# Reading out the turned states of a selective scan: one tile in four by ScalarE and TensorE, or all four by VectorE

## The chip, the cores and the metric

The kernel runs on one core of one Trainium2 chip. The metric is the device time of one execution in microseconds. The kernel before takes 4747.85 us (median of 3 runs, 4745.96 to 4754.6).

## The reference, cut to what matters

A block of a network over 8 sequences of 1024 tokens of width 256, in fp32. Each sequence passes through two selective scans (Mamba, one forward and one over the flipped sequence; inner width 512, 16 states), and then through an attention part with 16 weighted experts.

```python
def step(h, ins):
    dt_t, u_t, B_t, C_t = ins
    h = jnp.exp(dt_t[..., None] * A) * h + (dt_t * u_t)[..., None] * B_t[:, None, :]
    y_t = jnp.einsum('bdn,bn->bd', h, C_t)
    return (h, y_t)
...
y = jnp.moveaxis(ys, 0, 1) + u * Dp
y = y * jax.nn.silu(z)
return jnp.einsum('bld,ed->ble', y, Wout)
...
x = x + ga * _L0_attn_ref(h, ...)        # y_fwd + y_bwd of two such scans
x = x + gb * _L0_ffn_ref(h, ...)         # softmax-gated experts around a causal attention
```

The change touches how `y_t` is formed: for each token the 16 states `h` are weighed by `C_t` and summed, and `u * Dp` is added.

## The kernel before

**Tiling.** One sequence (a "batch") is four units: two halves of 512 tokens of the forward scan and two of the backward one. A unit has 16 steps, one for each state n, and a step has 4 blocks j of 128 channels. So a batch has 256 slots, and a slot is one scan over 128 channels by 512 tokens.

**The pipeline of a slot.** ScalarE makes the decay `dec` in one of two PSUM banks (L1333). GpSimd makes the input `binp` in a ring of four (L1483). VectorE runs the scan into `hst` (L1726). When the four scans of a step are there, TensorE turns one tile of 128 tokens per slot from `hst` into a bank of `hT` by four transposes (L1094), so that tokens lie on partitions, where C is a scalar per partition. Then the tile is read out, weighed by C:

- tiles t = 0, 1, 2 of a step (`FWD`): VectorE adds `hT * C` to `acc` in one instruction (L1706);
- tile t = 3 (`BACK`): ScalarE writes `hT * C` to `wgt` (L1301, the function `weigh`), and TensorE turns it back and adds it in the PSUM bank `ysum` (L1102, the function `back`). `Y0` (L982) begins this sum with `u * D`, and `YE` on ScalarE (L1291) brings it to `ybuf` at the end of the unit.

`acc` begins with `u * D` by the stage `W` (L934 on TensorE, L1193 on ScalarE). At the end of a unit, `yT` turns the three tiles of `acc` (L990), VectorE gates each with `sz` (L1557; for t = 3 it reads `ybuf`), and `yo` multiplies by `Wout` (L998).

**PSUM.** Eight banks: two `hT` (`HRING`), two `dec`, three `side` for everything else, one `ysum`.

**The order.** Each engine walks over the 256 slots of a batch. In a slot it first does its part of the scan's pipeline (the function `core`) and then the pieces that a written table (`TABLE`) gives for this slot and engine: 64 rows of 4 slots. Pieces belong to the batch in work, to the next one (+, its preparation) or to the one before (-, its experts and attention). In the table `q` is a product with the experts' weights (L1027, gathered by VectorE at L1653), `S`, `PT`, `PV`, `OT`, `FO` the attention of a tile of 128 tokens, `sl` and `zs` the two large Silu of a unit on ScalarE (L1187, L1231; between two loads of activation tables), `D` and `sp` the softplus. The turn is 4 slots behind the scan (`TURN`), the read-out 5 (`READ`). A turn waits for the four scans of its step and for the read-out that last used its bank of `hT`; a decay waits for the scan that last used its bank of `dec`. The last batch's experts and attention follow the last slot (the epilogue), where the pieces go round all banks but `ysum`.

Of the kernel before, what the change touches and what calls it, by code (L numbers as in the profile page):

```python
# [18 lines left out]
P = 128  # L19
# [24 lines left out]
HRING = 2  # L44
# [7 lines left out]
BACK = (3,)  # L52
FWD = (0, 1, 2)
GRING = 2
BLAG = 2
# [15 lines left out]
def banks_of(stage, k):  # L71
# [53 lines left out]
24| q.31- / U:3.1 /  / Xa:2 X:2
25| W:2.0 W:2.1 D:2.0 / q.32- / q.33- / yo:0.2
26| D:2.1 / q.34- /  / q.35-
27| D:2.2 Z:1.0 / q.36- /  / q.37- q.38-
28| q.39- / D:2.3 / q.40- / W:2.2
29| Z:1.1 / q.41- / q.42- / q.43-  # L130
30| q.44- C:2 /  / q.45- / q.46- yo:0.3
31| W:2.3 q.47- / Z:1.2 /  / q.48-
32|  / q.49- Z:1.3 q.50- q.51- / q.52- q.53- / yT:1.0
33| q.54- q.55- /  / yT:1.1 yo:1.0 / Y0:2
34| q.56- / Va:3.0 yT:1.2 / V:3.0 /
35| q.57- / q.58- yo:1.1 / q.59- / q.60-
36| q.61- / q.62- q.63- / a_T.0- a_T.1- a_T.2- a_T.3- / S.0-
37| PT.0- PV.0- Z:2.0 / OT.0- / S.1- FOa.0- / FO.0-
38| PT.1- Va:3.1 / PV.1- /  / V:3.1 S.2-
39| OT.1- / U:3.2 / U:3.3 / FOa.1-  # L140
40|  / FO.1- PT.2- / PV.2- / S.3-
41| Va:3.2 V:3.2 / OT.2- /  / Va:3.3 V:3.3
42|  / FOa.2- /  / FO.2- PT.3- Xa:3 PV.3- X:3
43| S.4- D:3.0 /  / OT.3- D:3.1 / D:3.2
44| yo:1.2 /  / FOa.3- /
45| FO.3- PT.4- /  / D:3.3 / PV.4- S.5-
46| Z:2.1 / OT.4- W:3.0 / FOa.4- / FO.4- W:3.1
47|  / Z:2.2 PT.5- /  / W:3.2
# [72 lines left out]
55| Z:3.1 /  / Z:3.2 Z:3.3 /
56| p_xn.0+ / p_T.0+ / p_T.1+ / p_xn.1+
57| p_T.2+ p_T.3+ / U:0.0+ /  / U:0.1+
58|  / zs:3 /  / V:0.0+
59|  / U:0.2+ / V:0.1+ U:0.3+ /
60|  /  / V:0.2+ / V:0.3+ sl:0+
61|  / U:1.0+ X:0+ /  / D:0.0+
62| sp:0.0+ / D:0.1+ / sp:0.1+ / D:0.2+
63| W:0.0+ / sp:0.2+ /  / D:0.3+ U:1.1+ sp:0.3+
POOL  # L230
 0| ad:0.3 dm:0.3 /  /  / yo:2.3-
 1|  /  /  / yo:3.0-
# [46 lines left out]
48|  /  / M.5- / yo:1.3
49|  / dg:0.3+ /  /  # L280
50| FO.4- /  /  / M.6-
51| FO.5- /  /  / FO.6-
52|  / M.7- /  / FO.7-
53|  /  / yo:2.0 /
54|  / yo:2.1 / p_pw+ /
55| p_h.0+ p_h.1+ / p_h.2+ p_h.3+ / p_pw2.0+ /
56|  / p_pw2.1+ /  / p_base.0+
57|  /  /  /
58|  /  /  /
59|  /  / p_base.1+ /  # L290
60| yo:2.2 / p_base.2+ /  /
61| dg:0.4+ / p_base.3+ /  /
62|  /  / ad:0.0+ dm:0.0+ /
63| ad:0.1+ /  / dm:0.1+ ad:0.2+ dm:0.2+ /
DVE
 0| yo:2.3- /  /  / yT:3.0-
 1|  / yT:3.1- yo:3.0- yT:3.2- / yT:3.3- yo:3.1- / yo:3.2-
 2| yo:3.3- / l_st- /  /
 3|  /  /  /
# [60 lines left out]
SP  # L360
 0| bs:0 /  / p_base.2 / p_base.3
# [1415 lines left out]
```

## Time and profile before

| | us |
|---|---|
| median of 3 runs | 4747.85 |
| the profiled execution | 4755.82 |
| its span | 4753.7 |
| TensorE busy | 4200.6 (88%) |
| VectorE busy | 4198.5 (88%) |
| GpSimd busy | 3518.3 (74%) |
| ScalarE busy | 2956.8 (62%) |
| granted TensorE clock, mean | 0.952 |

The busy time of an engine is the time in which at least one of its instructions ran, so instructions that overlap are not counted twice. The mean time of one instruction, in a row of a group, is from its own start to its own end. The idle time of a group is what the engine stood still just before its instructions, with what ended it.

### The profile page before, as it was taken

What the parts mean: (1) busy time and instruction counts of PE and PEld (TensorE: products, weight loads), DVE (VectorE), ACT (ScalarE), POOL (GpSimd) and SP (SyncE); (2) the same over time, 40 slices, a digit from 0 to 9 for tenths busy, and PEclk for the clock granted to TensorE, in tenths of its full rate; (3) what the DMA queues carried; (4) which work ended last, traced back from release to release, by engine and by line L of the source; (5) the groups of instructions that cost most, each with busy time, mean ns of one, the idle gap of its engine ahead of it and who ended that gap; (6) DMA issues with size and microseconds to landing.
All of it is one profiled execution on the core that took longest, in us unless ns stands there. A gap on an engine that the chain in (4) does not pass through costs nothing. (4 is left out here: it accounts for less than half of the span.)

```text
span 4753.7 us, 72552 instructions
## 1 busy us (share of the span) xinstructions
PE 4200.6 (88%) x22704; PEld 3120.2 (66%) x22704; DVE 4198.5 (88%) x5952; ACT 2956.8 (62%) x5136; POOL 3518.3 (74%) x2977
## 2 busy tenths in 40 slices
PE   5787789998899988998999988999899998899878
PEld 2554566775677757776677756677567775677677
DVE  2898899998999889998899889999899988998963
ACT  4665666577665676666766666657766567656621
POOL 4777887689776797768876788768877679776821
PEclk7898899999999999999999999999999999999979
DMA  2111111111111111111111112111111111111110
GB/s 77 36 45 37 59 51 44 60 41 60 47 48 55 55 51 40 59 45 55 51 52 47 49 51 60 43 60 43 56 50 50 54 55 51 40 54 49 48 33 27
DMA packets 149157, 236.35 MB, mean 50 GB/s; under 512 B 19592, under 2 KB 70792, under 8 KB 147376
## 3 DMA queue, kind: packets, MB, share of 16 engines
q10 hardware_dynamic: 73728, 134.25, 9.3%
q1 hardware_dynamic: 75056, 97.47, 6.4%
q8 instruction: 192, 3.15, 0.3%
q14 instruction: 181, 1.48, 0.1%
HBM read 205.40 MB, written 26.26 MB: 49 GB/s over the span
## 5 line engine op out<-in xcount | busy, mean ns | idle before, releaser
L1483 POOL TENSOR_TENSOR binp<-dub,brow 128x512 f32<-128x512 f32 x2048 | 2576.8, 1275 | 669.6 <-DVE hst L1726 661.8
L1333 ACT ACTIVATE dec<-dtb,aneg 128x512 f32<-128x512 f32 x2048 | 1402.7, 689 | 1031.4 <-DVE hst L1726 989.2
L1094 PE MATMUL hT<-ident,hst 128*128 128x128 f32 x8192 | 1279.5, 285 | 310.7 <-DVE acc L1706 277.4
L1094 PEld LDWEIGHTS hT<-ident,hst 128*128 128x128 f32 x8192 | 978.6, 146 | 796.7 <-DVE hst L1726 413.5
L1726 DVE TENSOR_TENSOR_SCAN hst<-dec,binp 128x512 f32<-128x512 f32 x1024 | 1230.3, 1212 | 161.8 <-POOL binp L1483 100.5
L1726 DVE TENSOR_TENSOR_SCAN hst<-dec,carry,binp 128x512 f32<-128x512 f32 x1024 | 1291.9, 1272 | 80.3 <-ACT dec L1333 65.8
L1706 DVE SCALAR_TENSOR_TENSOR acc<-hT,ct,acc 128x512 f32<-128x512 f32 x1536 | 1116.2, 727 | 64.9 <-PE hT L1094 64.0
L1027 PE MATMUL side<-wexp,h2T 128*128 128x192 f32 x3800 | 705.5, 332 | 35.1 <-ACT us L1182 20.8
L1027 PEld LDWEIGHTS side<-wexp,h2T 128*128 128x128 f32 x3800 | 621.0, 193 | 70.2 <-DVE bufh L1653 24.0
L916 PE MATMUL side<-upad,cdiag 128*128 128x512 f32 x1024 | 482.3, 600 | 0.0
L1301 ACT ACTIVATE wgt<-hT,ct 128x512 f32<-128x512 f32 x512 | 344.1, 672 | 38.1 <-PE hT L1094 37.7
L1653 DVE SCALAR_TENSOR_TENSOR bufh<-side,rw,bufh 128x192 f32<-128x192 f32 x890 | 322.1, 406 | 21.5 <-PE side L1027 21.5
L1102 PE MATMUL ysum<-ident,wgt 128*128 128x128 f32 x2048 | 324.4, 283 | 0.3 <-ACT wgt L1301 0.3
L916 PEld LDWEIGHTS side<-upad,cdiag 128*128 128x128 f32 x1024 | 181.7, 192 | 158.8 <-issue 158.2
L971 PE MATMUL side<-xnT,win 128*128 128x512 f32 x512 | 267.2, 648 | 7.3 <-ACT sz L1227 4.8
L910 PE MATMUL side<-xnT,win 128*128 128x512 f32 x512 | 249.6, 614 | 10.0 <-ACT xnT L1167 8.7
L1102 PEld LDWEIGHTS ysum<-ident,wgt 128*128 128x128 f32 x2048 | 254.9, 147 | 0.6 <-ACT wgt L1301 0.6
L998 PE MATMUL side<-wout,yg 128*128 128x256 f32 x992 | 243.7, 391 | 0.8 <-DVE yg L1557 0.5
L998 PEld LDWEIGHTS side<-wout,yg 128*128 128x128 f32 x992 | 187.6, 198 | 23.4 <-issue 0.7
L1427 POOL TENSOR_TENSOR dtb<-dtb,dub 128x512 f32<-128x512 f32 x128 | 162.9, 1273 | 38.5 <-ACT dtb L1222 38.5
L1463 POOL TENSOR_TENSOR bufh<-attn,rw 128x1024 f32<-128x1024 f32 x56 | 106.5, 1901 | 106.6 <-DVE attn L1686 105.7
L1432 POOL TENSOR_TENSOR dub<-dtb,us 128x512 f32<-128x512 f32 x128 | 163.1, 1275 | 2.6
(240 smaller groups left out, 4691.6 us busy)
## 6 DMA issues: line engine op xcount, KB each, us to landing
brow<-b_scratch ACTq DMA_DIRECT2D x512, 256.0 KB, 3.2
wexp<-in_wqkv SPq DMA_DIRECT2D x64, 384.0 KB, 3.7
hyt<-partial_scratch SPq DMA_DIRECT2D x128, 128.0 KB, 2.3
bufx<-in_x SPq DMA_DIRECT2D x8, 1024.0 KB, 5.9
partial_scratch<-bufx SPq DMA_DIRECT2D x8, 1024.0 KB, 5.4
partial_scratch<-hyt SPq DMA_DIRECT2D x64, 128.0 KB, 1.8
wexp<-in_wo SPq DMA_DIRECT2D x8, 1024.0 KB, 5.0
out<-ft SPq DMA_DIRECT2D x64, 128.0 KB, 1.7
```

Source lines behind the costliest of these rows:

```text
L916: mm = pe.matmul(bk[0][:], cdiag[:, j, k, :], upad[:, j % 2, k:k + UL], start=(k == 0), stop=(k == NTAP - 1))
L971: mm = pe.matmul(bk[0][:], win[back][:, k, DI + j * P:DI + (j + 1) * P], xnT[:, k, lo:lo + UL], start=(k == 0), stop=(k == KD - 1))
L998: mm = pe.matmul(bk[0][:, 0:D], yg[:, k % 2, j, :], wout[s // 2][:, j, :], start=(j == 0), stop=(j == J - 1))
L1027: mm = pe.matmul(bk[0][:, h * QW:(h + 1) * QW], h2T[:, k, t * P:(t + 1) * P], wq[:, g % 2, k, e * QW:(e + 1) * QW], start=(k == 0), stop=( ...
L1094: mm = pe.transpose(hT[hbank(q)][:, j * P:(j + 1) * P], hst[:, i % 2, j, t * P:(t + 1) * P], ident[:])
L1102: mm = pe.matmul(ysum[n][:, j * P:(j + 1) * P], wgt[:, (len(BACK) * i + n) % GRING, j * P:(j + 1) * P], ident[:], is_transpose=True, start ...
L1301: act.activation(wgt[:, g % GRING, :], hT[hbank(q)][:], ACT.Copy, scale=ct[:, s % 2, q % J, i % NS:i % NS + 1]).then_inc(s_wgt, 1)
L1333: act.activation(dec[r % DRING][:], dtb[:, s % 2, j, :], ACT.Exp, scale=aneg[s // 2][:, j, n:n + 1]).then_inc(s_dec, 1)
L1483: pool.tensor_tensor(binp[:, r % RING, :], dub[:, s % 2, j, :], brow[:, i % BROWS, :], ALU.mult)\
L1653: ins = dve.scalar_tensor_tensor(v, src, w, v, ALU.mult, ALU.add)
L1706: dve.scalar_tensor_tensor(v, hT[hbank(q)][:], ct[:, s % 2, t, n:n + 1], v, ALU.mult, ALU.add)\
L1726: dve.tensor_tensor_scan(hst[:, i % 2, j, :], dec[r % DRING][:], binp[:, r % RING, :], first, ALU.mult, ALU.add).then_inc(s_scan, 1)
```

## The change

No tile is in `BACK` any more, and `BACK`, `FWD`, `weigh`, `back`, `Y0`, `YE`, `wgt`, `ybuf` and `ysum` are gone. VectorE reads out all four tiles of a step; `W`, `acc` and `yT` have four tiles. The bank of `ysum` becomes a third bank of `hT` (`HRING` 3). The tables of the order are others.

```diff
-HRING = 2
+HRING = 3
-BACK = (3,)
-FWD = (0, 1, 2)
-GRING = 2
-BLAG = 2
...
 TABLE = """
 PE
...
-33| q.54- q.55- /  / yT:1.1 yo:1.0 / Y0:2
+33| q.54- q.55- / yT:1.0 yT:1.1 / q.56- q.57- / q.58- yo:1.0
...
-        acc = sb("acc", [P, 2, len(FWD), DI])
-        wgt = sb("wgt", [P, GRING, DI])
-        ybuf = sb("ybuf", [P, len(BACK), DI])
+        acc = sb("acc", [P, 2, UT, DI])
...
-        ysum = [ctx.enter_context(nc.psum_tensor(f"ysum{i}", [P, 512], F32)) for i in range(len(BACK))]
...
             def W(b, s, j, bk, tn, seg):
-                for n, t in enumerate(FWD):
-                    mm = pe.matmul(bk[0][:, n * P:(n + 1) * P], us[:, j, t * P:(t + 1) * P], ddiag[:, j, :],
+                for t in range(UT):
+                    mm = pe.matmul(bk[0][:, t * P:(t + 1) * P], us[:, j, t * P:(t + 1) * P], ddiag[:, j, :],
...
             def turn(b, q):
                 i, t = q // J, q % J
                 need(pe, s_scan, done(b, SLOTS, J * i + J - 1))
-                need(pe, *read_of(b, held_by(q)))
+                need(pe, s_acc, reads_before(b, q))
...
-            def weigh(b, q):
-                act.wait_ge(s_turn, done(b, SLOTS, q))
-                need(act, s_back, done(b, len(BACK) * STEPS, g - GRING))
-                act.activation(wgt[:, g % GRING, :], hT[hbank(q)][:], ACT.Copy,
-                               scale=ct[:, s % 2, q % J, i % NS:i % NS + 1]).then_inc(s_wgt, 1)
...
             def core(b, r, seg):            # VectorE
-                if (r - READ) % J in FWD and not (seg == "first" and r < READ):
+                if not (seg == "first" and r < READ):
                     read_out(b, r - READ)
```

On VectorE, where the second unit of a batch ends and the third begins, before the change. `hT0` and `hT1` are the two banks of turned states, `dec0` and `dec1` those of the decay; the L1726 rows are scans, the L1706 rows read-outs, the L1653 rows pieces `q`.

```order
L1706 SCALAR_TENSOR_TENSOR acc<-hT0,ct,acc 128x512
L1726 SCALAR_TENSOR_TENSOR hst<-dec0,binp 128x512
L1726 SCALAR_TENSOR_TENSOR hst<-dec1,binp 128x512
L1706 SCALAR_TENSOR_TENSOR acc<-hT0,ct,acc 128x512
L1653 SCALAR_TENSOR_TENSOR bufh<-side0,rw,bufh 128x192 x2
L1726 SCALAR_TENSOR_TENSOR hst<-dec0,binp 128x512
L1706 SCALAR_TENSOR_TENSOR acc<-hT1,ct,acc 128x512
```

The same place after the change (scans are L1650 there, read-outs L1630, `q` L1578).

```order
L1630 SCALAR_TENSOR_TENSOR acc<-hT2,ct,acc 128x512
L1650 SCALAR_TENSOR_TENSOR hst<-dec0,binp 128x512
L1630 SCALAR_TENSOR_TENSOR acc<-hT0,ct,acc 128x512
L1578 SCALAR_TENSOR_TENSOR bufh<-side0,rw,bufh 128x192 x2
L1578 SCALAR_TENSOR_TENSOR bufh<-side1,rw,bufh 128x192 x2
L1650 SCALAR_TENSOR_TENSOR hst<-dec1,binp 128x512
L1630 SCALAR_TENSOR_TENSOR acc<-hT1,ct,acc 128x512
```

Two scans that stood next to each other now have a read-out between them, and the read-outs go round three banks.

On ScalarE, around the large Silu (`us<-us`) that stands in the second unit of a batch, before the change: a weighing stands between decays.

```order
L1182 ACTIVATE us<-side,vecs 128x512
L1333 ACTIVATE dec<-dtb,aneg 128x512 x2
L1301 ACTIVATE wgt<-hT,ct 128x512
L1333 ACTIVATE dec<-dtb,aneg 128x512
L1187 ACT_TABLE_LOAD
L1187 ACTIVATE us<-us 128x2048
L1188 ACT_TABLE_LOAD
L1333 ACTIVATE dec<-dtb,aneg 128x512
```

The same Silu after the change (decays are L1262).

```order
L1262 ACTIVATE dec<-dtb,aneg 128x512
L1133 ACTIVATE us<-side,vecs 128x512
L1262 ACTIVATE dec<-dtb,aneg 128x512
L1138 ACT_TABLE_LOAD
L1138 ACTIVATE us<-us 128x2048
L1139 ACT_TABLE_LOAD
L1262 ACTIVATE dec<-dtb,aneg 128x512 x2
```

The weighing is gone; the Silu with its two table loads still stands whole between two decays.

On TensorE, around the product that makes the experts' logits (L1016), before the change.

```order
L1094 MATMUL hT<-ident,hst 128x128 x4
L1016 MATMUL side<-simn,h2T 128x16 x16
L1094 MATMUL hT<-ident,hst 128x128 x4
L1102 MATMUL ysum<-ident,wgt 128x128 x4
L910 MATMUL side<-xnT,win 128x512 x2
L916 MATMUL side<-upad,cdiag 128x512 x2
```

The same product after the change (L989; turns are L1067).

```order
L1067 MATMUL hT<-ident,hst 128x128 x8
L989 MATMUL side<-simn,h2T 128x16 x16
L901 MATMUL side<-upad,cdiag 128x512 x4
L1067 MATMUL hT<-ident,hst 128x128 x4
L956 MATMUL side<-xnT,win 128x512 x2
```

The four transposes into `ysum`, once in every four slots, are gone.

## Rows read from the trace of the kernel before

**Rows 1.** Engines over the span: busy us, share, instructions.

```profile
PE 4200.6 (88%) x22704; PEld 3120.2 (66%) x22704; DVE 4198.5 (88%) x5952; ACT 2956.8 (62%) x5136; POOL 3518.3 (74%) x2977
```

**Rows 2.** Busy time of PE, PEld, DVE, ACT, POOL by batch (first, second, last, sum of eight).

```profile
99.20:606.60 507.40, 397.37 (x1849) 258.72 (x1850) 442.69 (x500) 334.26 (x557) 401.67 (x337) 0.87 0.15 44
606.60:1172.10 565.50, 511.80 (x2838) 382.40 (x2837) 521.74 (x740) 368.26 (x642) 441.10 (x373) 0.98 0.17 51
...
4004.40:4550.00 545.60, 490.06 (x2733) 377.98 (x2731) 513.84 (x708) 337.45 (x577) 403.85 (x333) 0.94 0.15 47
sum 4450.80, PE 3966.64 PEld 2937.18 DVE 4090.41 ACT 2881.71 POOL 3452.98; mean PE 495.83 PEld 367.15 DVE 511.30 ACT 360.21 POOL 431.62
```

**Rows 3.** Groups by line: busy, mean ns of one, idle before.

```profile
L1706 DVE SCALAR_TENSOR_TENSOR acc<-hT,ct,acc 128x512 f32<-128x512 f32 x1536 | 1116.2, 727 | 64.9 <-PE hT L1094 64.0
...
L1301 ACT ACTIVATE wgt<-hT,ct 128x512 f32<-128x512 f32 x512 | 344.1, 672 | 38.1 <-PE hT L1094 37.7
...
L1557 DVE TENSOR_TENSOR yg<-side,sz 128x512 f32<-128x512 f32 x96 | 65.2, 680 | 17.3 <-issue 9.0 <-PE side L990 8.2
...
L1557 DVE TENSOR_TENSOR yg<-ybuf,sz 128x512 f32<-128x512 f32 x32 | 33.3, 1042 | 1.5 <-PE hT L998 0.8 <-PE side L998 0.7
```

**Rows 4.** VectorE in order of time: start, us, instruction.

```profile
1304.59 0.73 DVE L1706 SCALAR_TENSOR_TENSOR acc<-hT,ct,acc 128x512 f32<-128x512 f32 x1
1305.23 1.21 DVE L1726 TENSOR_TENSOR_SCAN hst<-dec,binp 128x512 f32<-128x512 f32 x1
1306.36 0.73 DVE L1706 SCALAR_TENSOR_TENSOR acc<-hT,ct,acc 128x512 f32<-128x512 f32 x1
```

**Rows 5.** What VectorE waited for in the third batch: us, times, longest.

```profile
DVE hst L1726 <- ACT dec L1333: 12.1, 15, 1.3
DVE acc L1706 <- PE hT L1094: 7.2, 8, 2.5
DVE hst L1726 <- POOL binp L1483: 6.3, 9, 1.5
DVE hst L1726 <- PE hT L1094: 3.7, 6, 1.4
DVE stx L1498 <- POOL bufh L754: 2.9, 1, 2.9
```

**Rows 6.** The same, in the first batch.

```profile
DVE hst L1726 <- POOL binp L1483: 62.4, 3, 59.6
DVE hst L1726 <- ACT dec L1333: 27.8, 17, 4.2
DVE acc L1706 <- PE hT L1094: 17.8, 14, 2.5
DVE hst L1726 <- PE hT L1094: 9.5, 9, 2.4
```

**Rows 7.** Busy time by unit in the third batch, columns as in Rows 2.

```profile
1172.10:1316.00 143.90, 126.35 (x708) 95.89 (x707) 134.51 (x201) 90.20 (x175) 115.39 (x99) 0.96 0.14 47
1316.00:1449.40 133.40, 125.09 (x712) 97.44 (x711) 130.49 (x180) 80.96 (x128) 96.62 (x79) 0.99 0.17 54
1449.40:1595.80 146.40, 141.03 (x780) 107.24 (x778) 130.20 (x191) 93.13 (x166) 103.03 (x85) 0.97 0.14 45
1595.80:1741.40 145.60, 124.08 (x647) 86.14 (x646) 127.08 (x173) 104.28 (x176) 126.28 (x113) 0.95 0.19 57
```

**Rows 8.** In order of time, around a large Silu: start, us, idle before.

```profile
1381.68 1.28 ACT L1187 ACT_TABLE_LOAD   x1
...
1382.97 1.91 ACT L1187 ACTIVATE us<-us 128x2048 f32<-128x2048 f32 x1
1384.90 1.28 ACT L1188 ACT_TABLE_LOAD   x1
...
1386.92 1.28 DVE L1726 TENSOR_TENSOR_SCAN hst<-dec,carry,binp 128x512 f32<-128x512 f32 x1 [1.03 <-ACT dec L1333]
```

**Rows 9.** Instructions on `ysum`, third batch: PE, PEld, ACT busy.

```profile
1172.10:1741.40 569.30, 44.12 (x288) 35.13 (x288) 2.39 (x4) 0.97 0.16 51
```

More of the change, by code:

```diff
@@ new lines @@
+ 8| Xa:1 X:1 / W:1.0 D:1.0 /  / q.1-
+ 9| D:1.1 /  / q.2- / q.3- U:2.0
+10| q.4- / q.5- /  / q.6-
+11| q.7- / W:1.1 D:1.2 /  / q.8-
+12| Z:0.3 / q.9- / q.10- /
+13|  /  / W:1.2 / D:1.3 q.11-
+14| q.12- / q.13- / q.14- / q.15- W:1.3
+15| q.16- q.17- / q.18- /  / Va:2.0
+16| C:1 /  / q.19- V:2.0 / U:2.1
+17| yT:0.0 /  / q.20- Va:2.1 /
+18| V:2.1 / q.21- /  / q.22- yo:0.0
+19|  /  / U:2.2 q.23- / U:2.3
+20|  / q.24- / q.25- / q.26-
+21|  / q.27- / yT:0.1 Va:2.2 / V:2.2 Va:2.3
+22|  / V:2.3 / q.28- / yT:0.2
@@ new lines @@
+47|  / Z:2.2 / D:3.3 / OT.5-
+48| W:3.2 / FOa.5- FO.5- / PT.6- /
+49| W:3.3 / PV.6- Z:2.3 / OT.6- /
+50| S.7- / FOa.6- FO.6- PT.7- /  / PV.7-
+51|  /  / OT.7- / yT:2.0 FOa.7- FO.7- yT:2.1
+52|  / yo:2.0 /  /
+53|  / yT:2.2 yo:2.1 Z:3.0 / yT:2.3 /
+54|  /  / Z:3.1 / Z:3.2 Z:3.3
+55| p_T.0+ p_T.1+ /  /  / yo:2.2
+56|  /  / p_T.2+ p_T.3+ / U:0.0+ U:0.1+
+57| Va:0.0+ / V:0.0+ /  / U:0.2+ Va:0.1+
+58| V:0.1+ / U:0.3+ /  /
+59| Va:0.2+ / V:0.2+ /  / Va:0.3+ V:0.3+
+60|  / U:1.0+ /  / Xa:0+ X:0+
+61| D:0.0+ D:0.1+ / W:0.0+ /  / yo:2.3
@@ new lines @@
+62|  /  / D:0.2+ / U:1.1+ W:0.1+
+63|  / D:0.3+ /  /
+ACT
+ 0|  /  /  / W:0.2
+ 1| W:0.3 / C:0 /  /
+ 2|  /  /  /
+ 3|  /  /  / l_n.0- V:1.0
+ 4| V:1.1 /  / Z:0.0 l_n.1- / l_T.0-
+ 5|  /  / U:1.2 l_T.1- / Z:0.1
+ 6| l_T.2- / U:1.3 /  / l_T.3-
+ 7| l_sq- / V:1.2 V:1.3 /  / sl:1
+ 8| l_ge- / Z:0.2 X:1 /  / W:1.0
+ 9|  / D:1.0 /  / D:1.1 sp:1.0
+10|  / U:2.0 /  /
+11|  / sp:1.1 / D:1.2 / W:1.1
+12| Z:0.3 /  / sp:1.2 /
+13|  /  / W:1.2 / D:1.3
+14|  / sp:1.3 / zs:0 /
+15|  /  / W:1.3 /
+16|  /  / C:1 / V:2.0
@@ new lines @@
+17|  / U:2.1 /  /
+18|  /  /  / V:2.1
+19|  /  / U:2.2 /
+20|  /  / U:2.3 /
+21|  /  /  /
+22|  / V:2.2 /  / V:2.3
+23| sl:2 /  /  /
+24|  / X:2 /  / W:2.0
+25| D:2.0 /  / sp:2.0 / D:2.1 Z:1.0
+26|  /  / Z:1.1 /
+27| D:2.2 sp:2.1 C:2 /  / W:2.1 /
+28| Z:1.2 /  / sp:2.2 /
+29|  / D:2.3 / W:2.2 /
+30|  /  /  /
+31| sp:2.3 /  / U:3.0 /
+32|  /  / Z:1.3 / W:2.3
+33| zs:1 /  /  /
+34|  /  /  / U:3.1
+35|  /  / V:3.0 /
+36|  /  /  /
+37| U:3.2 a_T.0- / a_T.1- a_T.2- a_T.3- / E.0- / PT.0- Z:2.0
+38| Z:2.1 / E.1- OT.0- /  / V:3.1 PT.1-
@@ new lines @@
+39|  /  / E.2- V:3.2 / U:3.3
+40| OT.1- /  /  / PT.2-
+41|  /  /  / V:3.3
+42| OT.2- sl:3 / E.3- / PT.3- X:3 /
+43| D:3.0 sp:3.0 / OT.3- / E.4- / D:3.1
+44|  / PT.4- /  / W:3.0 C:3
+45| W:3.1 / OT.4- sp:3.1 / D:3.2 /
+46| E.5- sp:3.2 /  / PT.5- /
+47|  /  / Z:2.2 E.6- / D:3.3
+48| OT.5- sp:3.3 W:3.2 /  /  /
+49| PT.6- W:3.3 /  / Z:2.3 / OT.6-
+50|  /  / E.7- / PT.7-
+51|  /  / OT.7- /
+52|  / zs:2 /  /
+53|  / p_n.0+ /  / p_n.1+
+54|  /  / Z:3.0 /
+55| p_xn.0+ Z:3.1 / Z:3.2 / p_T.0+ Z:3.3 / p_T.1+
@@ new lines @@
+56| p_xn.1+ / p_T.2+ p_T.3+ /  /
+57| U:0.0+ / U:0.1+ / V:0.0+ /
+58|  / U:0.2+ / zs:3 / V:0.1+ U:0.3+
+59|  /  /  / V:0.2+
+60|  / V:0.3+ sl:0+ /  / U:1.0+
+61| X:0+ / D:0.0+ / sp:0.0+ / D:0.1+
+62| sp:0.1+ /  / W:0.0+ / D:0.2+
+63| sp:0.2+ / U:1.1+ / D:0.3+ / sp:0.3+ W:0.1+
+POOL
+ 0| dm:0.3 /  /  /
+ 1|  /  /  /
+ 2| yo:2.3- / yo:3.0- / yo:3.1- / yo:3.2-
+ 3| yo:3.3- /  /  / l_pw-
+ 4|  / l_h.0- / l_h.1- /
+ 5|  /  / l_h.2- /
+ 6| l_h.3- /  /  / dg:2.0
+ 7|  / l_rn- /  /
+ 8|  /  /  /
+ 9|  /  /  / ad:1.0
@@ L251 @@
+10|  /  /  /
+11| dm:1.0 /  /  /
+12| ad:1.1 dm:1.1 / dg:2.1 /  /
+13|  /  /  /
+14| ad:1.2 /  /  /
+15| dg:2.2 ad:1.3 /  / dm:1.2 /
+16| dm:1.3 /  /  /
+17|  / dg:2.3 /  / dg:2.4
+18|  /  /  /
+19|  / yo:0.0 /  /
 20|  /  /  /
@@ L291 @@
[L291 to L294, printed above, removed]
-DVE
[L296 to L299, printed above, removed]
+34|  /  /  /
+35| yo:1.0 /  /  /
+36|  /  /  /
+37|  /  / yo:1.1 M.0- /
+38| dg:0.0+ /  /  /
+39|  /  / M.1- / dg:0.1+
+40|  /  /  / FO.0-
+41|  /  /  / M.2- dg:0.2+
+42| FO.1- /  /  / M.3-
+43|  /  / ad:3.0 /
+44| FO.2- /  / dm:3.0 M.4- /
@@ new lines @@
+45| yo:1.2 /  / FO.3- /
+46| ad:3.1 / ad:3.2 / dm:3.1 / dg:0.3+
+47| M.5- dm:3.2 /  / yo:1.3 / FO.4-
+48| ad:3.3 dm:3.3 /  /  /
+49|  /  / M.6- /
+50| FO.5- /  /  /
+51|  /  / M.7- / FO.6-
+52|  / FO.7- /  /
+53| yo:2.0 /  / p_pw+ /
+54| p_h.0+ p_h.1+ / p_h.2+ / p_pw2.0+ /
+55| p_h.3+ /  / p_pw2.1+ / yo:2.1
+56|  /  /  /
+57|  / p_base.0+ /  /
+58|  /  / dg:0.4+ /
+59|  / p_base.1+ /  / p_base.2+
+60|  /  /  /
+61| yo:2.2 p_base.3+ /  /  /
+62| ad:0.0+ /  / dm:0.0+ / ad:0.1+
+63|  / dm:0.1+ / ad:0.2+ / dm:0.2+ ad:0.3+
@@ new lines @@
+ 8|  / l_gt- q.0- /  /
+ 9| q.1- /  /  / q.2-
+10| q.3- / q.4- /  / q.5-
+11| q.6- q.7- /  /  / q.8-
+12|  /  /  / q.9-
+13|  /  / q.10- /
+14| q.11- / q.12- / q.13- / q.14- q.15-
+15|  / q.16- / q.17- /
+16| q.18- /  /  / q.19-
+17|  / yT:0.0 / q.20- /
+18|  /  / q.21- /
+19|  / q.22- yo:0.0 /  / q.23-
+20|  /  /  / q.24-
+21| q.25- q.26- / q.27- /  /
+22|  / yT:0.1 /  / q.28-
+23|  / yT:0.2 yo:0.1 q.29- /  /
+24| q.30- /  /  / yT:0.3 q.31-
+25|  / q.32- / yo:0.2 /
+26| q.33- /  /  / q.34-
+27|  /  /  / q.35-
@@ new lines @@
+28|  / q.36- / q.37- / q.38- q.39- q.40-
+29| yo:0.3 /  / q.41- / q.42-
+30| q.43- / q.44- / q.45- / q.46- q.47- q.48-
+31|  /  /  /
+32| q.49- q.50- / q.51- /  / q.52-
+33| q.53- q.54- / q.55- yT:1.0 yT:1.1 / q.56- q.57- / q.58-
+34|  / yo:1.0 /  /
+35|  / q.59- /  / q.60-
+36| yT:1.2 yo:1.1 /  / q.61- q.62- / q.63-
+37|  /  / S.0- yT:1.3 / PV.0- S.1-
+38|  /  /  / FO.0-
+39| PV.1- / S.2- /  /
+40|  /  /  / FO.1-
+41| yo:1.2 PV.2- / S.3- /  /
+42| FO.2- /  /  / PV.3-
+43| S.4- /  /  /
+44| FO.3- /  / PV.4- /
@@ L353 @@
+45|  /  /  / S.5-
+46|  / FO.4- /  / yo:1.3
+47| PV.5- / S.6- /  /
+48|  /  / FO.5- /
+49|  / PV.6- /  /
+50|  / S.7- / FO.6- /
+51| PV.7- /  /  /
+52| FO.7- / yT:2.0 yT:2.1 /  /
+53| yo:2.0 p_st+ /  / yT:2.2 / yo:2.1
+54|  / yT:2.3 / p_st2.0+ /
+55|  /  / p_st2.1+ /
+56|  / yo:2.2 /  /
 57|  /  /  /
@@ L717, in hbank, with reads_before @@
             return (q % SLOTS) % HRING
[L719 to L728 removed]
+        def reads_before(b, q):
+            d = next(d for d in range(1, SLOTS) if hbank(q - d) == hbank(q))
+            return b * SLOTS + q - d + 1
         def holder(tenant, b):
@@ L1095, in turn @@
                 mm.then_inc(s_turn, 1)
[L1097 to L1105 removed]
             def core(b, r, seg):
[L1108 to L1110 removed]
+                if seg != "prologue" and not (seg == "first" and r < TURN):
                     turn(b, r - TURN)
[L1112 to L1121 removed]
             pe.wait_ge(s_vc, 9)
@@ L1317, in core @@
                 fetch(b, r, seg)
-                if seg != "prologue" and (r - READ) % J in BACK and not (seg == "first" and r < READ):
-                    weigh(b, r - READ)
             def decay(b, r, seg):
```

480 lines of the change are left out of this document (119 added, 361 removed).

## The prediction

> **What bounds the kernel now.** I read the engines' busy times first. VectorE and TensorE both stand at 88% of the span of 4753.7 us [rows 1], so the averages don't say which of them sets the pace. Next the stretches by batch; a batch begins with the first of its 256 scans. The scan loop takes 4450.8 of the 4753.7 us [rows 2]: 507.4 us for the first batch, 545.6 for the last, and (4450.8 - 507.4 - 545.6) / 6 = 566.3 for each of the six between. In these six VectorE is busy (4090.41 - 442.69 - 513.84) / 6 = 522.3 us, idle 44.0; TensorE is busy 513.2 of 566.3. In the first batch VectorE is idle 64.7 us (there are no experts and no attention of an earlier batch), in the last 31.8. The idle time of VectorE in the whole loop is 4450.8 - 4090.4 = 360.4 us. This is the number that decides the case: a change that gives VectorE work is hidden only as far as this idle time gives way.
>
> Then the waits of VectorE in a middle batch [rows 5]: 12.1 us for decays of ScalarE, 10.9 for turned states (7.2 of read-outs, 3.7 of scans), 6.3 for inputs of GpSimd, 2.9 once for the layer norm; the other 12 us are about ten round trips of the side work. By unit [rows 7] VectorE is idle 9.4, 2.9, 16.2 and 18.5 us. In the second unit it is busy 98% of the time, with TensorE at 94%: so the pipeline can feed VectorE nearly without a hole.
>
> **The change part by part.** VectorE gets 16 x 4 = 64 more read-outs in a batch, 512 in all. A row of their group says 727 ns for one [rows 3]. But the order in time shows that the next instruction starts before that end: a read-out starts at 1304.59 and the scan behind it at 1305.23, 0.64 us later, and that scan, 1.21 us long, is followed after 1.13 [rows 4]. As the busy time counts overlap once, a read-out in a full queue costs 0.64 us: 64 x 0.64 = 41.0 us in a batch. The Trainium skill says in "VectorE: DVE Perf Modes", The DRAIN you can't avoid, that the next operation of this engine doesn't start until the pipe is empty. If that meant the shown end, a read-out would cost the full 0.727 us, 46.5 us in a batch, and the forecast below would be 44 us higher; the rows of this case show starts 0.09 us ahead of the shown end, so I go by 0.64.
>
> The gating of the fourth tile reads a PSUM bank again, not `ybuf`: 680 ns against 1042 [rows 3], 4 times in a batch, -1.4 us. Sum of VectorE's work: +39.6 us in a batch, +317 in all.
>
> ScalarE loses 512 weighings of 672 ns [rows 3], 43 us in a batch, and the copy of `ysum`, 2.4 us [rows 9]; its copies of `W` grow by a third (16 in a batch, under 3 us). TensorE loses 44.1 us of work on `ysum` in a batch [rows 9], and gets 16 more products in `W` and 16 more transposes in `yT`; at 44.12 / 288 = 0.153 us each that is 4.9 us. So TensorE goes from 513 to about 474 us in a batch, ScalarE from 368 to about 325. GpSimd's work is the same, 441 us [rows 2]. None of these gains is on the path by itself: the engine that gets the work has the most already. VectorE alone now needs 522.3 + 39.6 = 561.9 us in a middle batch that took 566.3.
>
> What remains is how much idle time is left around these 561.9 us. The bounds are 0 (no unit of rows 7 is below 2.9) and 44 (nothing gives way); I take the four kinds apart. By kind:
> - turned states, 10.9 us: the third bank frees TensorE from the wait for the last read-out, and there is no weighing or `ysum` ahead of a turn. I leave 2.
> - decays, 12.1 us: in every fourth slot there was no read-out, so two scans stood next to each other, and ScalarE had a weighing too. Now each slot is at least 1.13 + 0.64 = 1.77 us, against a decay of about a weighing's length (672 ns, the same size, rows 3). The large Silu keeps its form, though: with its table loads it holds ScalarE 1.28 + 1.91 + 1.28 us, and the scan behind waited 1.03 [rows 8]. There are two in a unit, eight in a batch. One more read-out covers 0.64 of such a hole. I leave 4.
> - inputs of GpSimd, 6.3 us: GpSimd doesn't get faster, VectorE gets slower, so it is further ahead. I leave 3.
> - round trips and the layer norm, 15 us: these are latencies of a chain through other engines; TensorE and ScalarE answer a little sooner. By the second unit, where there are next to none, part of it is a question of the order. I leave 7.
>
> That makes 16 us; a middle batch takes 561.9 + 16 = 577.9, +11.6, six times +70. The first batch: busy 442.7 + 39.6 = 482.3; of its 64.7 us idle, 27.3 were for turned states and 27.8 for decays [rows 6]; I leave 25, which makes 507.3, no change. The last: busy 513.8 + 39.6 = 553.4, of its 31.8 idle I leave 14, 567.4, +22. Ahead of the loop nothing of weight changes (the 59.6 us of the first wait, rows 6, are for the preparation). After the loop one more read-out is flushed, +1; the experts' products there run on TensorE, which isn't changed, and the attention has one bank more to go round, for which I take nothing. The sum is 70 + 0 + 22 + 1 = +93: span 4847, with the 2.1 us around it 4849. The profiled execution of before (4755.8) was 8 us above the median, so against the median it is 4841; I say **4840 us**, 1.9% slower.
>
> **The rivals.**
> *The holes fill up (faster).* The 317 us of work go into 360.4 us of holes. The break-even is 43 us left in the whole loop, 5.4 in a batch. The mechanism: with read-outs in every slot and three banks, all four units run like the second, in which the queue of VectorE is never empty, and its place is the third and fourth unit, which give 34.7 of the idle time [rows 7]. If 1 us is left in a unit, 32 in all, the time is 11 less than before, 4737; at 1.5, 48 in all, it is 4753. Against it: GpSimd is busy 126.3 of 145.6 us in the fourth unit and TensorE 141 of 146.4 in the third [rows 7], and the Silu stay. Chance 0.05 for faster, 0.07 for a middle result within 0.2%.
> *The clock falls.* The granted clock is 0.98 in a middle batch, with TensorE busy 90%, and 0.87 in the first, with it busy 397 of 507 us, 78% [rows 2]. After the change it would be busy 474 of 578, 82%, near the first batch. At a clock as there its work would grow, and turned states be late again: in the first batch VectorE waited 27.3 us for them [rows 6], with two banks. If 14 us of idle time come back in each of seven batches, the time is 4840 + 98 = 4938. The Trainium skill ("TensorE: Matmul & The Clock Gate", Part 1: The HAM clock gate) has an engine that stands idle fall back to half its clock, which speaks for this rival; the trace agrees that the less busy stretches have the lower clock. Against it: 104 us of slack and the third bank. Chance 0.2.
> *Nothing gives way.* The waits only change their names, as each hole is a round trip. Then all 317 us are added: 5063. Against it stands the second unit. Chance 0.03.
> That the change doesn't do what it says can't be: the order shows all read-outs on VectorE.
>
> **How the numbers follow.** The forecast (slower, 8 to 24 us idle in a middle batch) has 0.65. About 0.2% is what can be told from no change here. Faster 0.05, within it 0.07, slower 0.88. The low end, 4775, has 6 us left in a batch and a shorter first batch; the high end, 4935, is the fallen clock.
>
> **What the profile after would show.** The read-out group has 2048 instructions of about 727 ns, VectorE's busy time is near 4198.5 + 317 = 4515 us, ScalarE's near 2610. A middle batch takes 572 to 586 us. In a middle batch the waits of VectorE for turned states are below 3 us in place of 10.9 [rows 5]. Waits for decays stand behind the Silu. It is wrong if VectorE's busy time rises by 370 (then the full duration counts), if the waits for turned states stay, or if a middle batch is not longer than 566 us.

## The result and the profile after

The kernel after the change takes 4875.01 us (median of 3 runs, 4870.52 to 4880.44) against 4747.85: a ratio of 1.026, 95% interval 1.0247 to 1.0276. The profiled execution took 4870.52 us, its span 4868.1. Engines over the span, busy us, share and instructions, as in [rows 1]:

```profile
span 4868.1 us, 68633 instructions
PE 4077.0 (84%) x20784; PEld 2949.0 (61%) x20784; DVE 4501.8 (92%) x6464; ACT 2667.6 (55%) x4592; POOL 3517.9 (72%) x2977
```

VectorE's busy time rose by 303 us, TensorE's and ScalarE's fell by 124 and 289. By batch (columns as in [rows 2]; the rows answer to those):

```profile
99.30:611.40 512.10, 381.10 (x1615) 242.77 (x1616) 479.60 (x564) 300.91 (x495) 403.45 (x338) 0.85 0.14 44
611.40:1192.20 580.80, 498.31 (x2598) 360.95 (x2597) 559.99 (x806) 332.25 (x574) 440.61 (x372) 0.96 0.16 50
...
4098.50:4667.20 568.70, 473.07 (x2491) 352.51 (x2490) 552.31 (x773) 299.55 (x507) 402.73 (x333) 0.93 0.15 46
sum 4567.90, PE 3848.11 PEld 2767.27 DVE 4391.97 ACT 2593.98 POOL 3452.23; mean PE 481.01 PEld 345.91 DVE 549.00 ACT 324.25 POOL 431.53
```

The six middle batches take (4567.9 - 512.1 - 568.7) / 6 = 581.2 us each, +14.9; VectorE is busy 560.0 in one (+37.7) and idle 21.2 (44.0 before). So 6 x 14.9 + 4.7 (first) + 23.1 (last) - 2.7 (what lies around the loop) = 114.4, the difference of the spans. The medians are 127 apart because the profiled execution of before was 8 us above its median and this one 4.5 below.

By unit of the third batch, as in [rows 7]:

```profile
1192.20:1339.40 147.20, 122.94 (x637) 90.08 (x636) 143.12 (x216) 83.36 (x155) 114.61 (x99) 0.94 0.14 46
1339.40:1480.60 141.20, 124.84 (x673) 92.01 (x671) 141.20 (x199) 67.31 (x109) 94.38 (x78) 1.00 0.17 52
1480.60:1630.50 149.90, 135.69 (x737) 100.73 (x735) 142.39 (x214) 84.94 (x154) 108.00 (x89) 0.99 0.14 44
1630.50:1773.80 143.30, 114.01 (x559) 77.04 (x557) 133.47 (x182) 96.54 (x160) 124.52 (x111) 0.94 0.18 57
```

In the second unit VectorE has no idle time left at all: 141.20 of 141.20 us. TensorE is busy 2993.93 / 6 = 499.0 us in a middle batch (the row stands below), 14 less than before. The fourth unit alone got shorter (145.6 before). VectorE's waits in that batch, as in [rows 5]:

```profile
DVE hst L1650 <- ACT dec L1262: 7.8, 7, 2.3
DVE ft L1620 <- PE side L1058: 4.2, 2, 3.1
DVE hst L1650 <- POOL binp L1411: 3.7, 4, 1.4
DVE acc L1630 <- PE hT L1067: 1.8, 5, 0.8
DVE hst L1650 <- PE hT L1067: 0.4, 2, 0.3
```

The groups of the read-out and of the gating, as in [rows 3] (all gatings of this row read a PSUM bank now):

```profile
L1630 DVE SCALAR_TENSOR_TENSOR acc<-hT,ct,acc 128x512 f32<-128x512 f32 x2048 | 1489.1, 727 | 20.8 <-PE hT L1067 19.8
...
L1482 DVE TENSOR_TENSOR yg<-side,sz 128x512 f32<-128x512 f32 x126 | 84.6, 683 | 3.0 <-issue 1.6 <-PE side L964 0.8
```

### The profile page after: what moved, and what is told of

It reads as the page before. It is cut to its first block, busy times and chain, and to the rows that moved or that the text cites. A ratio compares the mean times of both kernels' runs of the same rounds, so it can differ in the third digit from the quotient of the medians.

```text
span 4868.1 us, 68633 instructions
## 1 busy us (share of the span) xinstructions
PE 4077.0 (84%) x20784; PEld 2949.0 (61%) x20784; DVE 4501.8 (92%) x6464; ACT 2667.6 (55%) x4592; POOL 3517.9 (72%) x2977
## 4 chain that ended last, share of the span: by engine, by line
DVE 35%; POOL 20%; PE 19%; issue 18%; ACT 6%; DMA 1%; DVEq 1%; ACTq 0%; POOLq 0%; SPq 0%
DVE hst L1650 13%; DVE acc L1630 13%; POOL binp L1411 12%; PE hT L1067 4%; DVE bufh L1578 4%; PE side L901 3%; PE side L1000 3%; POOL bufh L737 1%; POOL bufh L739 1%; POOL dub L1360 1%; POOL dtb L1355 1%; ACT dec L1262 1%; DVE stx L1426 1%; PE side L1035 1%; PE side L1053 1%
## 5 line engine op out<-in xcount | busy, mean ns | idle before, releaser
L1262 ACT ACTIVATE dec<-dtb,aneg 128x512 f32<-128x512 f32 x2048 | 1404.5, 689 | 1535.3 <-DVE hst L1650 1459.8
L1067 PE MATMUL hT<-ident,hst 128*128 128x128 f32 x8192 | 1282.7, 291 | 393.0 <-DVE acc L1630 198.5
L1067 PEld LDWEIGHTS hT<-ident,hst 128*128 128x128 f32 x8192 | 1005.9, 149 | 869.2 <-DVE hst L1650 565.4
L1630 DVE SCALAR_TENSOR_TENSOR acc<-hT,ct,acc 128x512 f32<-128x512 f32 x2048 | 1489.1, 727 | 20.8 <-PE hT L1067 19.8
L1650 DVE TENSOR_TENSOR_SCAN hst<-dec,carry,binp 128x512 f32<-128x512 f32 x1024 | 1305.1, 1274 | 50.2 <-ACT dec L1262 43.3
L1650 DVE TENSOR_TENSOR_SCAN hst<-dec,binp 128x512 f32<-128x512 f32 x1024 | 1243.6, 1214 | 112.5 <-POOL binp L1411 80.8
L901 PE MATMUL side<-upad,cdiag 128*128 128x512 f32 x1024 | 504.0, 622 | 5.5 <-ACT us L1133 3.8
L1578 DVE SCALAR_TENSOR_TENSOR bufh<-side,rw,bufh 128x192 f32<-128x192 f32 x886 | 318.9, 409 | 12.8 <-PE side L1000 12.8
L901 PEld LDWEIGHTS side<-upad,cdiag 128*128 128x128 f32 x1024 | 188.6, 200 | 167.9 <-issue 159.7
L971 PE MATMUL side<-wout,yg 128*128 128x256 f32 x1000 | 256.6, 402 | 38.6 <-DVE yg L1482 20.9
L895 PE MATMUL side<-xnT,win 128*128 128x512 f32 x512 | 256.2, 627 | 25.3 <-ACT xnT L1118 8.3
L948 PE MATMUL side<-xd,wdt 16*128 16x512 f32 x256 | 143.8, 646 | 35.4 <-DVE mxs L1601 9.8
L919 PE MATMUL side<-ddiag,us 128*128 128x128 f32 x1024 | 157.7, 304 | 9.0 <-DVE bufh L1578 6.0
L895 PEld LDWEIGHTS side<-xnT,win 128*128 128x128 f32 x512 | 92.8, 198 | 112.3 <-issue 83.7
```

Source lines behind the costliest of these rows:

```text
L895: mm = pe.matmul(bk[0][:], win[back][:, k, j * P:(j + 1) * P], x[:, ::-1] if back else x, start=(k == 0), stop=(k == KD - 1))
L901: mm = pe.matmul(bk[0][:], cdiag[:, j, k, :], upad[:, j % 2, k:k + UL], start=(k == 0), stop=(k == NTAP - 1))
L971: mm = pe.matmul(bk[0][:, 0:D], yg[:, k % 2, j, :], wout[s // 2][:, j, :], start=(j == 0), stop=(j == J - 1))
L1067: mm = pe.transpose(hT[hbank(q)][:, j * P:(j + 1) * P], hst[:, i % 2, j, t * P:(t + 1) * P], ident[:])
L1262: act.activation(dec[r % DRING][:], dtb[:, s % 2, j, :], ACT.Exp, scale=aneg[s // 2][:, j, n:n + 1]).then_inc(s_dec, 1)
L1578: ins = dve.scalar_tensor_tensor(v, src, w, v, ALU.mult, ALU.add)
```

## The experiments

Each was run beside the kernel before. The theory was that the read-outs cost VectorE's time and that idle time gives way to them in part. The main rival was that the new order, or the pipeline behind VectorE, makes the time. The change has three parts, the read-outs, the bank and the order, so the first runs take them apart. Rows of one kernel in this section are its six middle batches taken together; the columns are length, then busy time of PE, PEld, DVE, ACT and POOL, granted clock. For the kernel after the change that row is

```profile
611.40:4098.50 3487.10, 2993.93 (x15578) 2171.99 (x15577) 3360.06 (x4825) 1993.52 (x3439) 2646.05 (x2232) 0.96 0.16 50
```

and for the kernel before 3397.8 us with VectorE busy 3133.9 [rows 2].

### The read-outs and the bank in the old order

```diff
 TABLE: that of the kernel before, without
-Y0:0 Y0:1 Y0:2 Y0:3 (PE)   YE:0 YE:1 YE:2 YE:3- (ACT)
 with, on PE,
+yT:0.3 (slot 94)  yT:1.3 (146)  yT:2.3 (214)  yT:3.3- (5)
 and yT:3.0- to yT:3.2- and yT:0.0 one slot later
```

> Four read-outs by VectorE and three banks, as after the change, but with the order (the tables) of the kernel before; only the pieces that the structure needs are added or shifted by a slot or two. Theory A (the work on VectorE is the cost, the order only trims its idle time): VectorE's busy time in a middle batch is 560 us as after the change, and it is idle 20 to 35 us, so a middle batch takes 580 to 595 us and the whole 4870 to 4980. Rival B (the new tables cost the time, the read-outs are hidden): about 4750. Rival C (the order was fitted to the structure and an unfitted one is much worse): above 5000.

Measured: 4972.04 us, ratio to before 1.0467 (1.0445 to 1.0488). VectorE is busy as long as after the change; the idle time is 35 us a middle batch ((3570.3 - 3360.1) / 6):

```profile
617.40:4187.70 3570.30, 3024.54 (x15579) 2204.68 (x15577) 3360.10 (x4824) 1996.66 (x3439) 2649.16 (x2234) 0.95 0.15 49
```

Theory A holds at the end of its range. With three banks the new order is no cost; it is worth 97 us. Then the same with two banks:

```diff
-HRING = 3
+HRING = 2
```

> Four read-outs by VectorE with two banks of turned states and the order of the kernel before: the move of the read-out without the bank and without the new tables. Theory F: the third bank is worth 200 us or more in any order: 5150 to 5300 us against 4972 with three banks. Rival H (the new order needs the third bank, the old one was made for two): below 5080.

Measured: 5031.41 us, ratio 1.0594 (1.0576 to 1.0612). This is the move of the read-out by itself: +283 us for 328 us of instructions (512 x 0.64). The third bank takes 59 us off in this order, and the order 97 more. Rival H is right. What the waits of VectorE show for the six middle batches, first with two banks, then with three:

```profile
DVE hst L1650 <- ACT dec L1262: 61.5, 74, 2.4
DVE acc L1630 <- PE hT L1067: 50.7, 46, 3.5
DVE hst L1650 <- PE hT L1067: 15.6, 19, 3.2
DVE ft L1620 <- PE side L1058: 15.2, 6, 2.5
DVE bufh L1578 <- PE side L1000: 13.4, 18, 1.6
```

```profile
DVE hst L1650 <- ACT dec L1262: 64.5, 76, 2.0
DVE acc L1630 <- PE hT L1067: 46.9, 39, 3.5
DVE hst L1650 <- PE hT L1067: 19.1, 13, 3.2
...
DVE bufh L1578 <- PE side L1000: 7.7, 8, 1.3
```

The third bank did nothing for the waits for turned states: 66.3 us with two, 66.0 with three. What shrank is waiting for side work of TensorE: 79.3 us with two banks over all its rows, of which only the longest are shown, and 47.1 with three.

### The new order without the structure

```diff
 TABLE: that of the kernel after, without yT:s.3 on PE, with Y0 and YE where before had them;
 everything else is the kernel before
```

Its order lets the next unit overwrite `us` before `Y0` reads it, so the `u * D` of the fourth tile is that of other data; the work is the same.

> The structure of before (every fourth tile weighed by ScalarE and summed by TensorE, two banks) with the order of after. Theory A: VectorE's work falls back to 522 us a middle batch; the idle time is 44 to 60 us, so 566 to 582 us a batch and 4750 to 4880 in all, below the kernel after the change. Rival B (the tables cost the time): 4870 or more.

Measured: 4950.17 us, ratio 1.0416 (1.0398 to 1.0433). VectorE has 525 us of work a middle batch again and is idle 69 us of 594. Theory A's range was missed by 70 us: I had an unfitted order at 16 us of idle time above a fitted one, and it is 25. Rival B's number came out, yet not its cause, since the same order is the better one in the new structure. Each order is the better one in its own structure: crossing them costs 97 us on one side and 202 on the other. What in the structure decides this, the next run shows.

### The third bank in the new order

```diff
-HRING = 3
+HRING = 2
```

> The kernel after the change with two banks of turned states in place of three, nothing else. Theory A (the third bank takes away most of the 8 us of waits for turned states that went, 10.9 to 2.2 us in a middle batch): these waits come back to 6 to 12 us, and the time is 30 to 70 us above the kernel after the change. Rival D (the waits went because TensorE has less to do and VectorE is slower; a read-out in every slot leaves time enough to turn): they stay below 4 us and the time is within 15 us.

Measured: 5132.83 us, ratio 1.0802 (1.0786 to 1.0818), 258 us above the kernel after the change. Both expectations missed: the waits for turned states stay low (22.9 us of read-outs in six middle batches, 3.8 in one), and the time rises far more than by 70. The waits of VectorE in the six middle batches show where it went:

```profile
DVE hst L1650 <- ACT dec L1262: 100.6, 63, 2.9
DVE bufh L1578 <- PE side L1000: 68.2, 53, 2.6
DVE ft L1620 <- PE side L1058: 45.1, 27, 4.3
DVE ytmp L1489 <- PE side L971: 29.3, 12, 4.2
DVE acc L1630 <- PE hT L1067: 22.9, 49, 2.1
```

These are side work of TensorE and decays (44.3, 0.9 and 25.3 us for the first three with three banks). What grew besides is a wait on the other side, TensorE's for the read-out of the bank, over the whole span:

```profile
PE hT L1067 <- DVE acc L1630: 760.7, 773, 4.7
```

With three banks it reads 198.5 us, 247 times. In the traces TensorE's products run in the order of its program, so a turn that waits for its bank holds all that is queued behind it. At VectorE's longest wait in the third batch (start, us, idle before) a turn waited 1.42 us for a read-out, and the product that VectorE needed, L1058, stood behind it, at a granted clock of 1.00:

```profile
1666.37 0.63 PE L1067 MATMUL hT<-ident,hst 128*128 128x128 f32 x4 [1.42 <-DVE acc L1630]
...
1668.56 1.89 PE L1058 MATMUL side<-wexp,bufx 128*128 128x256 f32 x8
...
1670.49 0.42 DVE L1620 TENSOR_TENSOR ft<-side,gb_bc 128x256 f32<-128x256 f32 x1 [4.27 <-PE side L1058]
```

The rows show a second way:

```profile
1388.34 1.09 PE L1067 MATMUL hT<-ident,hst 128*128 128x128 f32 x4 [0.69 <-DVE acc L1630]
...
1393.92 2.93 PE L1000 MATMUL side<-wexp,h2T 128*128 128x192 f32 x8
...
1396.88 0.74 DVE L1578 SCALAR_TENSOR_TENSOR bufh<-side,rw,bufh 128x192 f32<-128x192 f32 x2 [2.64 <-PE side L1000]
```

From 1388.0 to 1397.5 TensorE's granted clock is 0.50, its lower level, 1.2 GHz. Eight such products took half as long in the kernel before, at a clock of 1.00:

```profile
1302.34 1.46 PE L1027 MATMUL side<-wexp,h2T 128*128 128x192 f32 x8
```

Over the span the clock is 0.913 with two banks and 0.941 with three. So both the queue and the clock have a part in the 258 us, and no run separates them.

With two banks the new order is the worse one in both structures: 5133 us against 5031 here, 4950 against 4748 with the fourth tile on ScalarE and TensorE. With three it is the better one, 4875 against 4972. What the new order needs is the third bank. The structure of before has none left for it, so that case was not run.

To see whether any free bank would do, I gave the freed one to the side work:

```diff
-HRING = 3
-SIDE = 3
+HRING = 2
+SIDE = 4
```

> The kernel after the change with two banks of turned states and four side banks: the freed bank goes to the side work, the rest is as in the two-bank kernel (5133 us). If the two-bank kernel is slow because TensorE stands at a turn until VectorE has read the bank, and the side work queued behind it is late (theory F), a side bank doesn't help: 5100 to 5135 us. If any bank more would do (rival G), it comes within 60 us of the kernel after the change, below 4935.

Measured: 5151.15 us, ratio 1.0849 (1.0831 to 1.0867). Theory F holds (its range missed by 16 us): a fourth side bank doesn't help. Last, with three banks again, TensorE's order inside a slot:

```diff
             for r, row in enumerate(PLAN[seg][engine]):
-                core(b, r, seg)
-                pieces(row, b, seg)
+                if engine == "PE":
+                    pieces(row, b, seg)
+                    core(b, r, seg)
+                else:
+                    core(b, r, seg)
+                    pieces(row, b, seg)
```

> The kernel after the change with TensorE doing the side pieces of a slot ahead of the turn of this slot, not behind it. Theory F (what costs is side work queued behind a turn that waits for VectorE): waits for side work fall, waits for turned states rise; within 40 us of the kernel after the change, either way. If turned states are needed at once (rival I), it rises by over 40 us.

Measured: 5375.83 us, ratio 1.132 (1.1303 to 1.1336), +501 on the kernel after the change. Rival I is right, a turn can't be late either. Theory F isn't tested by it where the loss is, though: with three banks side work of TensorE makes only some 26 us of waits in the six middle batches, so there was little to win, and two banks with a late turn were not run. Six middle batches:

```profile
DVE hst L1654 <- PE hT L1071: 239.9, 135, 6.0
DVE acc L1634 <- PE hT L1071: 179.6, 131, 5.9
```

### The price of a read-out

```diff
             def read_out(b, q):
+                if t == 3:
+                    dve.engine_nop().then_inc(s_acc, 1)
+                    return
```

> The kernel after the change without the read-out of tile 3 of each step (its sum over the states is left out; acc holds only u * D there). It prices the 512 read-outs where they stand. Theory A: VectorE's busy time falls by 0.64 us each, 329 us; the holes that the read-outs had filled come back in part, so the time falls by 240 to 310 us, to 4560 to 4630, below the kernel before by over 110 us. Rival E (the pipeline of decays and inputs is nearly as slow as VectorE): it falls by less than 150 us, and waits for decays and inputs take the place.

This kernel leaves out the states of the fourth tile. Measured: 4669.13 us (median of 2 runs), ratio to before 0.9826 (0.9806 to 0.9845), 206 us below the kernel after the change: 0.40 us for each of 512 read-outs. Both expectations missed; the truth lies between. Six middle batches:

```profile
590.60:3927.90 3337.30, 2960.01 (x15578) 2168.41 (x15578) 3128.71 (x4441) 1986.25 (x3439) 2640.84 (x2234) 0.96 0.17 52
```

Idle time is 34.8 us a batch without them, 21.2 with them. The kernel before stands 79 us above this kernel that reads three tiles only. That is the path over ScalarE and TensorE together with the older order and the two banks, not the path alone. The other way:

```diff
+                if t == 3:
+                    dve.scalar_tensor_tensor(extra[:], hT[hbank(q)][:], ct[:, s % 2, t, n:n + 1],
+                                             acc[:, s % 2, t, :], ALU.mult, ALU.add)
```

> The kernel after the change with one more read-out of tile 3 in each step, into a spare tile: 512 more instructions of the same form on VectorE, nothing else. If VectorE is now the bound nearly everywhere (theory A), they cost most of 0.64 us each: busy time +41 us a middle batch, idle time from 21 to 12 to 18, the whole +230 to +310 us, to 5105 to 5185. If a read-out is still hidden in good part (rival E), +100 to +200 us.

Measured: 5180.35 us, ratio 1.0905 (1.0887 to 1.0923), +305: 0.60 us each. Theory A holds. Six middle batches:

```profile
647.90:4365.10 3717.20, 3099.31 (x15578) 2238.29 (x15577) 3612.17 (x5209) 1997.77 (x3439) 2649.78 (x2233) 0.94 0.15 47
```

VectorE's busy time rose by 252.1 us for 384 read-outs, 0.66 each, and the idle time fell from 21.2 to 17.5 us a batch. The first 512 cost 0.40, the next 512 cost 0.60, and a read-out in a full queue costs 0.64: idle time is used up as VectorE fills.

### What ScalarE and TensorE gained

```diff
-                act.activation(us[:], us[:], ACT.Silu).then_inc(s_sl, 1)
-                act.preload_act_table_set(EXP_LN)
+                act.activation(us[:, 0, 0:1], us[:, 0, 0:1], ACT.Copy).then_inc(s_sl, 1)
 (and the same for sz)
```

> The kernel after the change with each large Silu and its two loads of tables on ScalarE replaced by a copy of one column (the two Silu are left out of the computation). It prices the holes that they leave in the decays. If the forecast's reading is right, most waits for decays go (7.8 us in a middle batch to below 4) and the whole falls by 20 to 45 us, to 4830 to 4855. If other things hold ScalarE (the four-piece normalisations, waits on TensorE), it falls by less than 15 us.

This kernel leaves the two Silu out. Measured: 4839.77 us, ratio 1.0189 (1.0174 to 1.0205), 35 below the kernel after the change, in the range of the expectation. Six middle batches, then VectorE's waits for inputs and decays in them:

```profile
591.80:4071.30 3479.50, 2999.30 (x15578) 2184.30 (x15577) 3360.72 (x4825) 1788.08 (x3343) 2645.12 (x2233) 0.96 0.16 50
```

```profile
DVE hst L1648 <- POOL binp L1409: 28.4, 36, 1.4
DVE hst L1648 <- ACT dec L1260: 25.9, 29, 1.2
```

With the Silu the decays' waits are 44.3: it explains 3.1 us a batch, and 4.3 have other causes. The expectation that most of them go, to below 4, missed. And the time of the six middle batches fell by only 7.6 us, 1.3 a batch, as waits for inputs rose from 20.6 to 28.4. Of the 28.7 us by which the span fell, 16.0 lie in the first batch, 3.6 ahead of the loop and 1.5 behind the middle batches. So the range was met by luck: the holes of the Silu cost little where the forecast counted on them.

```diff
+                if t == 3:                    # TensorE: this turn twice
+                    for j in range(J):
+                        pe.transpose(hT[hbank(q)][:, j * P:(j + 1) * P], hst[:, i % 2, j, t * P:(t + 1) * P], ident[:])
```

> The kernel after the change with each fourth turn done twice: four more transposes in a step on TensorE, as many as the turning back into the sum bank was before (about 38 us a middle batch), nothing else. It prices TensorE's relief. Theory A (TensorE has slack after the change): the time rises by less than 25 us, while the granted clock rises. If TensorE's load matters through the queue, as the two-bank kernel suggests for the bank, it rises by 30 to 100 us. If the lower clock is what costs (the rival of the prediction), a busier TensorE has a higher clock and the time doesn't rise, or falls.

Measured: 4896.96 us, ratio 1.0308 (1.0293 to 1.0323), +22; the mean granted clock went from 0.941 to 0.947. TensorE is busy 3130 us in six middle batches (2994 without), above its 3079 before the change, and it costs 22 us. Theory A holds, at the upper end of its range. The waits for turned states rose from 18.5 to 39.8 us in the six batches, with the doubled turn right ahead of a read-out.

```diff
+                if seg != "prologue" and r % J == 0 and not (seg == "first" and r < READ):   # ScalarE
+                    act.activation(extra[:], ident[:].unsqueeze(1).broadcast_to([P, J, P]), ACT.Copy)
```

> The kernel after the change with one copy of 128x512 on ScalarE in every fourth slot where the weighing was (512 in all, nothing waits for them). It prices ScalarE's relief. Theory A: ScalarE is busy 57% of a middle batch, but each extra 0.6 us can delay a decay: +5 to +30 us. If ScalarE's relief was worth nothing: within 5 us.

Measured: 4894.88 us, ratio 1.0303 (1.0288 to 1.0318), +20, in the range. The copy takes 615 ns, the weighing took 672. So the relief of ScalarE and of TensorE is worth some 20 us each, an estimate from adding like work to the kernel after the change, and little beside 206 us for the read-outs.

## Why the prediction came out as it did

The forecast was slower, 4840 us and +92; the time is 4875, +127, inside the range. Of the 35 us between them, 21 are in the terms below (114 us between the two spans where the sum had 93), and 12.5 come from how far the two profiled executions lay from their medians. Point by point:

- **What bounds the kernel.** VectorE's idle time in the loop decided it. The break-even was 43 us left; 4567.9 - 4392.0 = 176 us are left (360 before).
- **Price of a read-out.** 39.6 us more work in a middle batch was forecast, 37.7 came. By the full duration it would have been over 45. The fifth read-out, shown with 724 ns, added 0.66 us of busy time: in this kernel the next instruction doesn't wait for the shown end. What the Trainium skill says in "VectorE: DVE Perf Modes", The DRAIN you can't avoid, was read too strictly in the prediction: the same section adds that a next operation that is not held starts earlier. The starts in this trace agree: 0.64 us apart, 0.73 shown [rows 4].
- **Idle time left, the step that missed.** 16 us in a middle batch was forecast, 21.2 is measured; times six, 31 us. In the third batch decays have 7.8 us where I left 4, round trips and the layer norm (the waits not for decays, inputs or turned states) 7.7 where I left 7, inputs 3.7 where I left 3, turned states 2.2 where I left 2. I let the Silu stand for all of the decays' waits; the run without it shows that it makes less than half of them, and 1.3 us of a middle batch's time. In the third batch two of the other holes (1.2 and 1.0 us) stand behind four normalising copies in a row on ScalarE (L1097, L1118); that was read from the trace, not tried.
- **Relief of the other engines, mis-sized.** TensorE was to fall from 513 to 474 us in a middle batch; it fell to 499.0. The work on `ysum` went as forecast, but other products took longer, those of 128x512 for the convolution 619 ns (L901) in place of 598 (L916 before the change). ScalarE came to 332 us, not 325. Neither engine was the bound, so this hardly shows in the time.
- **The third bank, a step whose size came out by luck.** I wrote that it frees the turned states. In the old order it changed nothing there (66.3 against 66.0 us). The waits for turned states fell with the new order: 3.8 us of read-outs in a middle batch with two banks, where the old order has 8.5. What the bank does is take waits for it off TensorE: 760.7 to 198.5 us in the new order, which saved 258 us, and 544.1 to 92.3 in the old one, which saved 59. So the length of this wait isn't its price. The forecast had no term for this, and none for the order, though it counted on both through the idle time that gives way. Without bank and order the change would have been 283 us slower, not 127.
- **First batch.** 4.7 us longer, where none was forecast: 32.5 us idle against 25. The last: 568.7 against 567.4. Around the loop -2.7 against +1.
- **Rivals.** The holes didn't fill up (faster); only the second unit ran full. The clock of a middle batch fell only from 0.97 or 0.98 to 0.95 to 0.97, not to 0.87, and the waits for turned states stayed at 2.2 us; so the fallen clock as forecast, with 14 us of idle time back in a batch, is ruled out. A smaller share is open, as the clock did fall a little. That a busier TensorE costs 22 us at a higher clock suggests that its queue counts more here than its clock; no run held the one and changed the other. Nothing gives way (5063) is ruled out for the whole change, though the move by itself, at 5031, comes near it.

The decomposition, in measured medians: the move of the read-out +283 (5031), the third bank -59 (4972), the new order -97 (4875). The order of the steps matters: by way of the new order first, that order costs 101 (5133) and the bank is then worth 258.

## What to carry to other kernels

When work moves to the engine that has the most of it, price it at the start-to-start time in a full queue and then ask what idle time is left; here 512 read-outs of 0.64 us cost 0.40 each, the next 512 cost 0.60. A ring buffer between two in-order engines decouples more than its own data: a wait for a bank can also hold the unrelated work queued behind it, so look for its price in all waits of the bounding engine, not in those for the ring; here the queue was not separated from the clock. An order that was fitted to one structure can't be used to judge another: with two banks the new order loses 202 and 101 us, with three it wins 97.

## What the runs showed of the hardware

The shown duration of a VectorE instruction overlaps its follower: a read-out of 727 ns is followed after 0.64 us and a scan of 1.21 us after 1.13 [rows 4]. `tensor_tensor` with both inputs in SBUF took 1042 ns in the mean of 32 (681 to 1346) in a kernel whose GpSimd is busy 74%, and 680 ns with one input in PSUM [rows 3], 683 after the change. The granted clock of TensorE was 0.941 with it busy 84% of the span, and 0.947 with the fourth turn doubled. Eight products of 128x192 took 1.46 us at a clock of 1.00 and 2.93 us at 0.50. A table load on ScalarE took 1.28 us, and the large Silu began 1.29 us after the load's start [rows 8].
